# A gated delta-rule block: the triangular product and the scores go ahead of the first block product, and one exponential leaves the norms' chain

## The chip, the cores and the metric

The kernel runs on one core of a Trainium2 chip. The metric is the device time of one execution in microseconds; the time given for a kernel is the median of its runs.

## The reference, cut to what matters

```
x = x + attention(layernorm(x))      # x: 8 batches x 256 tokens x 256
x = x + mixture_of_experts(layernorm(x))

# attention: 16 key heads, 32 value heads, width 128
q, k, v, z = split(x @ W_qkvz);  b, a = split(x @ W_ba)
q, k, v = silu(causal_conv(q, k, v, 4 taps))
beta = sigmoid(b);  g = -exp(A_log) * softplus(a + dt_bias)
q, k = l2norm(q), l2norm(k)
for each token t:                     # state: 128 x 128 for each value head
    state = state * exp(g_t)
    delta = beta_t * (v_t - k_t @ state)
    state = state + outer(k_t, delta)
    o_t = q_t @ state
o = o * rsqrt(mean(o * o over all value heads) + eps) * (1 + norm_w) * silu(z)
out = o @ W_out
```

## The kernel before, in words

The recurrence is computed in chunks. A batch has two chunks of 128 tokens. Inside a chunk the recurrence becomes a triangular system, whose matrix is inverted in three steps: GpSimd inverts the 32x32 blocks on the diagonal, and TensorE joins them to 64x64 and then to 128x128. The inverse then multiplies the scaled values.

The work is a stream of items. One item is one key head (a pass n, 16 of them) and two batches (s, 4 of them), so there are 64 items. `run_stream` calls `slot(it)` once for each item on every engine. A slot is a hand-written order of steps that belong to several items: `it` itself, `before` (the item ahead of it), and `i1`, `i2`, `i3` (the next three). The second argument of a step is the batch of the pair or the column tile. Each engine has its own `slot` with its own order, and each engine runs its instructions in that order. Semaphores tie the engines: `wait(engine, signal, item, k)` lets the engine pass once the signal's count for that item is k.

The steps that matter here, in the order of the data:

- `kq_tile(i3, 0)`, TensorE (L430, `wkq`): the projection to keys and queries. ScalarE `tap_kq` (L836) and VectorE `taps_kq` (L1094, three instructions) make the convolution of it.
- `step1(i2, b)`, TensorE (L522, L524): the scores of two chunks. `decayed(i2, b)`, VectorE (L1089, two instructions), multiplies them by the decays E, which ScalarE makes in `decays` (L804, L806).
- `blocks_out(it.at(2))`, SyncE (L353): the 32x32 diagonal blocks go to DRAM, once both `decayed` are done. `lanes_in(i2)`, ScalarE's queue (L825): they come back, 512 KB, one block for each partition (tile AL).
- `invert(it.at(2))`, GpSimd (L1350, L1354, 62 instructions): the inverses of the blocks.
- `inverses_in(it.at(1))`, SyncE: the inverses go to DRAM (L364, `x_blocks`, 128 KB) and from there into Y (L372, four transfers of 32 KB).
- `diagonal_blocks(i1)`, VectorE (L1201, three transposes): the transposed inverses go into X; it signals `y_dg`. On VectorE these stand behind it: in a slot with s = 0 `weights_kq`, with s = 2 `weights_v` (L1041), and then `scaled_v(it, 1)` (L1139), which writes R0 and signals `r_0`.
- `phase0(it, 0)`, TensorE (L534): the first block product, which waits for `y_dg`. `take_u32` (VectorE L1122), `phase1` (TensorE L543), `take_x10` (VectorE L1130) and `take_y10` (ScalarE L892), `phase2` (TensorE L552) and `phase3` (L562) go on with it.
- `phase4(before, 1)`, TensorE (L573): the inverse, as a triangular matrix, times R0. It waits for `r_0` of the item before. `take_d0` (ScalarE L915), `phase5` (TensorE L582), `take_r1` (VectorE L1148), `phase6` (L591), `phase7` (L601, L603) follow.
- `gated` (VectorE L1159) and `add_heads` (L1179) take the output of a batch; `project_out` (TensorE L653) is the output projection, `add_output` (VectorE L1170) adds it.
- `norms(i2)`, ScalarE: a logarithm (L786) and three exponentials, nk (L790), rq (L792) and rq2 (L794). The third waits for `o_rq`, which VectorE's `add_squares` (L1189) signals.

The waits of the two TensorE steps:

```
phase0:  wait(pe, y_dg, it, 3); wait(pe, a_ab, it, 4); wait(pe, y_3, it, bi)
phase4:  wait(pe, y_3, it, bi + 1); wait(pe, r_0, it, bi + 1); wait(pe, d_1, it, bi)
scaled_v: wait(dve, b_nk, it, 1); wait(dve, v_ev, it, 2); wait(dve, ph4, it, bi)
```

Of the kernel before, what the change touches and what calls it, by code (L numbers as in the profile page):

```python
# [80 lines left out]
def wait(eng, signal, of, k):  # L81
    value = signal.value(of, k)
    if not isinstance(value, int) or value > 0:
        eng.wait_ge(signal.sem, value)
# [14 lines left out]
def block_kernel(nc, x, Wkq, Wv, Wz, Wo, cwkq, cwv, Wba, dt_bias, A_log, norm_w, Wg, W1, W3, W2, sw1, sw3, sw2,  # L99
                 out, g_dram, xd_dram, oe_dram, a_dram, x_dram):  # L100
    with ExitStack() as ctx:
# [189 lines left out]
        with nc.Block() as block:  # L291
# [121 lines left out]
            def _(pe):  # L413
# [102 lines left out]
                def step1(it, bi):  # L516
                    if not it.live:
                        return
                    b = 2 * (it.s % 2) + bi
                    wait(pe, kq_si, it, 2)  # L520
                    wait(pe, a_ab, it, 2 * bi)
                    mm(bank[2][:, :], KQ[:, b, 1, 0:P], KQ[:, b, :, :].rearrange("p a t -> p (a t)"),  # L522
                       start=True, stop=True)
                    mm(bank[3][:, 0:S], KQ[:, b, 1, P:S], KQ[:, b, :, P:S], start=True, stop=True)\  # L524
                        .then_inc(a_pe.sem, 1)

                def phase0(it, bi):
                    if not it.live:
                        return
                    wait(pe, y_dg, it, 3)  # L530
                    wait(pe, a_ab, it, 4)
                    wait(pe, y_3, it, bi)
                    for m in range(4):
                        ins = mm(bank[5][0:64, m * 64:m * 64 + 64], units(X, it, bi)[:, m, 0:64],  # L534
                                 blocks_of(a_units(it)[:, 4 * bi + m, :], 1), start=True, stop=True)
                    ins.then_inc(ph0.sem, 1)

                def phase1(it, bi):
                    if not it.live:
                        return  # L540
                    wait(pe, u_32, it, 2 * bi + 2)
                    for m in range(4):
                        ins = mm(bank[5][0:64, m * 64:m * 64 + 64], U32b[:, m, :],  # L543
                                 blocks_of(units(Y, it, bi)[:, m, :], 1), start=True, stop=True)
                    ins.then_inc(ph1.sem, 1)
# [99 lines left out]
                def project_out(it, bi):  # L645
                    if not it.live:
                        return
                    b = batch(it, bi)
                    wait(pe, wo_sc, it.n, 2)
                    wait(pe, z_mul, it, bi + 1)  # L650
                    for c in range(2):
                        for v in range(2):
                            ins = mm(bank[4][:, c * D:(c + 1) * D], zs[:, v, b * S + c * P:b * S + (c + 1) * P],  # L653
                                     wo[:, v, :], start=(v == 0), stop=(v == 1))
                    ins.then_inc(op_pe.sem, 1)

                def slot(it):
                    before, i1, i2, i3 = it.at(-1), it.at(1), it.at(2), it.at(3)
                    phase0(it, 0)
                    phase4(before, 1)  # L660
                    step1(i2, 0)

                    phase1(it, 0)
                    phase5(before, 1)
                    project_out(before, 0)
                    kq_tile(i3, 0)

                    phase2(it, 0)
                    phase6(before, 1)
                    step1(i2, 1)  # L670
                    v_tile(i1, 0)

                    phase3(it, 0)
                    phase7(before, 1)
                    kq_tile(i3, 1)

                    phase4(it, 0)
                    phase0(it, 1)
                    v_transpose(i1, 0)
                    v_tile(i1, 1)  # L680

                    phase5(it, 0)
                    z_tile(it, 0)
                    phase1(it, 1)
                    project_out(before, 1)

                    phase6(it, 0)
                    phase2(it, 1)
                    v_transpose(i1, 1)
                    z_and_sums(it, before, i3)  # L690

                    phase7(it, 0)
                    phase3(it, 1)
                    k_sums(i3)
# [27 lines left out]
            def _(act):  # L722
# [57 lines left out]
                def norms(it):  # L780
                    if not it.live:
                        return
                    s4 = slice(4 * it.s, 4 * it.s + 4)
                    wait(act, b_bias, it.at(-4), 1)
                    wait(act, kq_ss, it, 1)
                    a(lns[:, :, s4], bank[0][:, 0:8].rearrange("p (a t) -> p a t", a=2), ACT.Ln, bias=epsb[:, 1:2])\  # L786
                        .then_inc(b_ln.sem, 1)
                    wait(act, b_ln, it, 1)
                    wait(act, r_1, it.at(-4), 2)
                    a(nk[:, s4], lns[:, 1, s4], ACT.Exp, scale=0.5).then_inc(b_nk.sem, 1)  # L790
                    wait(act, op_ev, it.at(-4), 4)
                    a(rq[:, s4], lns[:, 0, s4], ACT.Exp, scale=-0.5).then_inc(b_rq.sem, 1)  # L792
                    wait(act, o_rq, it.at(-4), 1)
                    a(rq2[:, s4], lns[:, 0, s4], ACT.Exp, scale=-1.0).then_inc(b_rq.sem, 1)  # L794

# [135 lines left out]
                def slot(it):  # L931
                    before, i1, i2, i3 = it.at(-1), it.at(1), it.at(2), it.at(3)
                    norms(i2)
                    take_d0(before, 1)
                    decays(i2, 0)

                    decays(i2, 1)
                    gates_in(i3)
                    if it.s == 0:
                        weights_z(it.n)  # L940

                    tap_kq(i3, 0)
                    take_y10(it, 0)
                    take_u64(it, 0)
                    take_d1(before, 1)

                    tap_v(i1, 0)
                    take_y3(it, 0)
                    silu_kq(i3, 0)
                    square_o(before, 1)  # L950
                    tap_kq(i3, 1)
                    square_kq(i3, 0)
                    lanes_in(i2)

                    take_d0(it, 0)
                    silu_v(i1, 0)
                    tap_v(i1, 1)

                    silu_kq(i3, 1)
                    square_kq(i3, 1)  # L960
                    silu_z(it, 0)
                    if it.s == 0:
                        weights_kq(it.n + 1)

                    take_d1(it, 0)
                    take_y10(it, 1)
                    take_u64(it, 1)
                    silu_v(i1, 1)
                    silu_z(it, 1)
                    if it.s == 2:  # L970
                        weights_v(it.n + 1)

                    square_o(it, 0)
                    take_y3(it, 1)
                    if i3.live:
                        nc.scalar.preload_act_table_set(EXP_SET)
# [28 lines left out]
            def _(dve):  # L1005
# [197 lines left out]
                def slot(it):  # L1203
                    before, i1, i2, i3 = it.at(-1), it.at(1), it.at(2), it.at(3)
                    bias_j(i2)
                    add_squares(it.at(-2))
                    take_u32(it, 0)
                    add_heads(before, 0)
                    gated(before, 0)

                    take_x10(it, 0)
                    take_r1(before, 1)
                    decayed(i2, 0)
                    add_output(before, 0)

                    taps_kq(i3, 0)
                    scaled_v(it, 0)
                    decayed(i2, 1)
                    if it.s == 0:
                        weights_z(it.n)  # L1220

                    taps_v(i1, 0)

                    taps_kq(i3, 1)
                    take_u32(it, 1)
                    add_heads(before, 1)
                    gated(before, 1)

                    take_r1(it, 0)
                    take_x10(it, 1)  # L1230
                    taps_v(i1, 1)
                    add_output(before, 1)

                    diagonal_blocks(i1)
                    if it.s == 0:
                        weights_kq(it.n + 1)
                    if it.s == 2:
                        weights_v(it.n + 1)

                    scaled_v(it, 1)  # L1240
                    if it.s == 0:
                        weights_o(it.n)
# [555 lines left out]
```

## Time and profile before

| | us |
|---|---|
| median of 3 runs (2289.74 to 2308.17) | 2304.74 |
| the profiled execution | 2287.83 |
| its span, first to last instruction | 2286.1 |
| PE busy in the span | 2076.7 |
| DVE busy | 1489.4 |
| POOL busy | 1317.4 |
| ACT busy | 1249.9 |

PE is TensorE, DVE is VectorE, ACT is ScalarE, POOL is GpSimd, SP is SyncE. The mean granted TensorE clock is 0.949 of full speed over the span. The stream of slots lasts from about 105 to about 2060 us of the span; before it stand the first layer norm and the gates, behind it the experts.

### The profile page before, as it was taken

To read this page: it belongs to the slowest core of one execution; us is meant where nothing else is said; L and a number is where in the kernel's file an instruction comes from. 1 tells how busy PE (TensorE), PEld (TensorE's weight loads), DVE (VectorE), ACT (ScalarE), POOL (GpSimd) and SP (SyncE) were. 2 spreads that over 40 slices of the span, in tenths; PEclk is the share of its full clock that TensorE was granted. 3 is DMA by queue.
4 is the path that set the end of the run, shared out by engine and by line. 5 is a ranking of instruction groups with operands and counts; after the bars stand their busy time and mean duration, and the time that the engine had idled before them with its cause. 6 is when DMAs were issued, how large, how long until landed. Compare 5 with 4: busy or idle time off the path is not lost. (4 is left out here: it accounts for less than half of the span.)

```text
span 2286.1 us, 42386 instructions
## 1 busy us (share of the span) xinstructions
PE 2076.7 (91%) x13240; PEld 1522.5 (67%) x13240; DVE 1489.4 (65%) x2867; ACT 1249.9 (55%) x2731; POOL 1317.4 (58%) x4301
## 2 busy tenths in 40 slices
PE   5599999999999999999999999999999999985894
PEld 2367766777667777777677777677676767774473
DVE  5476776667676667777767677776667777644211
ACT  4466665566556556666665666666565566531121
POOL 2566666666666566666666666666566666630202
PEclk8799999999999999999999999999999999996997
DMA  3222222232222222222222222222222222103124
GB/s 102 61 61 52 60 54 56 52 66 51 53 57 52 57 61 58 55 61 57 55 52 64 55 53 56 56 58 56 59 60 53 55 64 52 42 19 113 55 89 135
DMA packets 267710, 138.80 MB, mean 61 GB/s; under 512 B 215168, under 2 KB 233568, under 8 KB 267360
## 3 DMA queue, kind: packets, MB, share of 16 engines
q1 hardware_dynamic: 240368, 65.31, 12.9%
q10 hardware_dynamic: 25584, 66.59, 10.5%
q0 software_dynamic: 1536, 4.20, 0.6%
q8 instruction: 108, 1.77, 0.3%
q14 instruction: 114, 0.93, 0.1%
HBM read 110.62 MB, written 25.43 MB: 60 GB/s over the span
## 5 line engine op out<-in xcount | busy, mean ns | idle before, releaser
L1350 POOL TENSOR_TENSOR tmpL<-AL,XL 128x60 f32<-128x60 f32 (+24 forms) x1984 | 569.4, 287 | 520.9 <-DMA AL<-a_blocks 370.4
L1354 POOL TENSOR_TENSOR XL<-XL,tmpL 128x60 f32<-128x60 f32 (+24 forms) x1984 | 579.4, 292 | 155.3
L1094 DVE SCALAR_TENSOR_TENSOR cbuf<-bank,ckq,cbuf 128x510 f32<-128x510 f32 (+2 forms) x384 | 286.7, 746 | 93.4 <-ACT cbuf L836 83.1
L1201 DVE STREAM_TRANSPOSE X<-Y 32x256 f32<-32x256 f32 x192 | 83.4, 434 | 349.5 <-DMA Y<-x_blocks 345.4
L1094 DVE SCALAR_TENSOR_TENSOR cbuf<-bank,cv,cbuf 128x510 f32<-128x510 f32 (+2 forms) x384 | 286.1, 745 | 14.1 <-ACT cbuf L863 3.0
L653 PE MATMUL bank<-wo,zs 128*128 128x256 f32 x1024 | 249.4, 386 | 2.0 <-DVE zs L1159 1.9
L1089 DVE TENSOR_TENSOR AB<-E,bank 128x1024 f32<-128x1024 f32 (+1 forms) x256 | 231.7, 946 | 8.2 <-ACT E L806 7.0
L653 PEld LDWEIGHTS bank<-wo,zs 128*128 128x128 f32 x1024 | 184.4, 190 | 27.5 <-issue 2.1
L430 PE MATMUL bank<-xnT,wkq 128*128 128x512 f16 x768 | 189.2, 383 | 0.6 <-DVE cbuf L1094 0.6
L430 PE MATMUL bank<-xnT,wv 128*128 128x512 f16 x768 | 186.6, 379 | 0.0
L836 ACT ACTIVATE cbuf<-bank,ckq 128x512 f32<-128x512 f32 x128 | 87.9, 687 | 175.9 <-PE bank L430 174.8
L534 PE MATMUL bank<-AB,X 128*64 128x64 f32 x1024 | 92.6, 238 | 87.9 <-DVE X L1201 87.9
L863 ACT ACTIVATE cbuf<-bank,cv 128x512 f32<-128x512 f32 x128 | 88.0, 687 | 136.4 <-PE bank L430 136.4
L601 PE MATMUL bank<-AB,D 128*128 128x256 f32 x512 | 160.1, 394 | 0.6 <-ACT D L922 0.6
L522 PE MATMUL bank<-KV 128*128 128x512 f32 x256 | 155.1, 692 | 3.0 <-DVE AB L1089 3.0
L880 ACT ACTIVATE zs<-bank 128x512 f32<-128x512 f32 x128 | 76.3, 596 | 126.0 <-PE bank L637 122.6
L534 PEld LDWEIGHTS bank<-AB,X 128*64 128x64 f32 x1024 | 74.2, 145 | 100.2 <-DVE X L1201 92.3
L804 ACT ACTIVATE E<-GB,biasJ 128x256 f32<-128x256 f32 x256 | 127.1, 496 | 17.5 <-DVE biasJ L1074 14.5
L637 PE MATMUL bank<-xnT,wz 128*128 128x512 f16 x384 | 135.4, 380 | 0.0
L922 ACT ACTIVATE D<-bank 128x256 f32<-128x256 f32 x128 | 49.0, 383 | 147.0 <-PE bank L591 145.5
L430 PEld LDWEIGHTS bank<-xnT,wkq 128*128 128x128 f16 x768 | 75.5, 99 | 74.3 <-issue 3.9
L430 PEld LDWEIGHTS bank<-xnT,wv 128*128 128x128 f16 x768 | 75.1, 98 | 70.2
(183 smaller groups left out, 4285.6 us busy)
## 6 DMA issues: line engine op xcount, KB each, us to landing
AL<-a_blocks ACTq DMA_DIRECT2D x64, 512.0 KB
GB<-g_rows ACTq DMA_DIRECT2D x63, 512.0 KB, 4.8
a_blocks<-AB SPq DMA_DIRECT2D x256, 32.0 KB, 1.6
x_blocks<-XL SPq DMA_DIRECT2D x64, 128.0 KB, 6.4
Y<-x_blocks SPq DMA_DIRECT2D x256, 32.0 KB, 2.0
AB<-in_W SPq DMA_DIRECT2D x12, 352.0 KB, 4.0
wst<-in_Wkq SPq DMA_DIRECT2D x16, 256.0 KB, 2.6
wst<-in_Wv SPq DMA_DIRECT2D x16, 256.0 KB, 2.5
```

Source lines behind the costliest of these rows:

```text
L430: ins = mm(out_, w[:, wh, kc, cols], xnT[:, xh, kc, blk * 512:(blk + 1) * 512], start=(i == 0), stop=(i == len(steps) - 1))
L522: mm(bank[2][:, :], KQ[:, b, 1, 0:P], KQ[:, b, :, :].rearrange("p a t -> p (a t)"), start=True, stop=True)
L534: ins = mm(bank[5][0:64, m * 64:m * 64 + 64], units(X, it, bi)[:, m, 0:64], blocks_of(a_units(it)[:, 4 * bi + m, :], 1), start=True, stop= ...
L601: mm(bank[4][:, v * S:(v + 1) * S], D0[:, bi, v * P:(v + 1) * P], AB[:, 2 * batch(it, bi) + v, 0:S], start=True, stop=False)
L637: ins = mm(bank[1][:, :], w[:, kc, P:2 * P], xnT[:, xh, kc, it.s * 512:(it.s + 1) * 512], start=(i == 0), stop=(i == 5))
L653: ins = mm(bank[4][:, c * D:(c + 1) * D], zs[:, v, b * S + c * P:b * S + (c + 1) * P], wo[:, v, :], start=(v == 0), stop=(v == 1))
L804: a(E[:, bi, v, 0:S], GB[:, it.s % 2, 2 * bi + v, :], ACT.Exp, bias=biasJ[:, v, t:t + 1])\
L863: a(cbuf[:, 1, :, :].rearrange("p b t -> p (b t)"), bank[1][:, :], ACT.Copy, scale=cv[:, vt, 3:4]).then_inc(v_w3.sem, 1)
L1089: v_.tensor_tensor(o, e, kk, ALU.mult).then_inc(a_ab.sem, 1)
L1094: ins = v_.scalar_tensor_tensor(out=c, in0=ps[:, :, 0:S - d], scalar=taps[:, 3 - d:4 - d], in1=c, op0=ALU.mult, op1=ALU.add)
L1350: g_.tensor_tensor(t, a_blk[:, j, j + 1:BLK].unsqueeze(1).to_broadcast([P, k, m]), XL[:, r, 0:k, j].unsqueeze(2).to_broadcast([P, k, m]), ...
L1354: ins = g_.tensor_tensor(o, o, t, ALU.subtract)
```

## The change

Three edits, none of which adds or removes an instruction. On TensorE `phase0(it, 0)` goes from the head of the slot to behind `step1(i2, 0)`, and `phase1(it, 0)` goes from ahead of `phase5(before, 1)` to behind `project_out(before, 0)`. On VectorE `take_u32(it, 0)` goes behind `gated(before, 0)`, and `take_x10(it, 0)` behind `add_output(before, 0)`. On ScalarE the exponential rq2 becomes a step of its own, `norm_squares(i2)`, which stands behind the decays and `gates_in(i3)`.

```diff
@@ TensorE, slot @@
                     before, i1, i2, i3 = it.at(-1), it.at(1), it.at(2), it.at(3)
-                    phase0(it, 0)
                     phase4(before, 1)
                     step1(i2, 0)
-
-                    phase1(it, 0)
+                    phase0(it, 0)
+
                     phase5(before, 1)
                     project_out(before, 0)
+                    phase1(it, 0)
                     kq_tile(i3, 0)
@@ ScalarE, norms @@
                     a(rq[:, s4], lns[:, 0, s4], ACT.Exp, scale=-0.5).then_inc(b_rq.sem, 1)
+
+                def norm_squares(it):
+                    if not it.live:
+                        return
+                    s4 = slice(4 * it.s, 4 * it.s + 4)
                     wait(act, o_rq, it.at(-4), 1)
                     a(rq2[:, s4], lns[:, 0, s4], ACT.Exp, scale=-1.0).then_inc(b_rq.sem, 1)
@@ ScalarE, slot @@
                     decays(i2, 1)
                     gates_in(i3)
+                    norm_squares(i2)
@@ VectorE, slot @@
                     bias_j(i2)
                     add_squares(it.at(-2))
-                    take_u32(it, 0)
                     add_heads(before, 0)
                     gated(before, 0)
-
-                    take_x10(it, 0)
+                    take_u32(it, 0)
+
                     take_r1(before, 1)
                     decayed(i2, 0)
                     add_output(before, 0)
+                    take_x10(it, 0)
```

## Rows read from the trace of the kernel before

**Rows 1.** The page, busy time, share of the span and instructions of each engine.

```profile
PE 2076.7 (91%) x13240; PEld 1522.5 (67%) x13240; DVE 1489.4 (65%) x2867; ACT 1249.9 (55%) x2731; POOL 1317.4 (58%) x4301
```

**Rows 2.** PE's waits, 200 to 2000 us: us in total, times, longest.

```profile
PE bank L534 <- DVE X L1201: 67.0, 47, 3.0
PE bank L573 <- issue: 8.2, 20, 0.5
```

**Rows 3.** PE in order of time, a slot with s = 2: start, duration.

```profile
1276.63 0.68 PE L534 MATMUL bank<-AB,X 128*64 128x64 f32 x8 [0.62 <-DVE X L1201]
1277.24 0.71 PE L573 MATMUL bank<-R,Y 128*128 128x128 f32 x4
1277.79 1.02 PE L522 MATMUL bank<-KV 128*128 128x512 f32 x2
...
1279.18 0.68 PE L543 MATMUL bank<-Y,U32b 128*64 128x64 f32 x8
...
1280.33 1.89 PE L653 MATMUL bank<-wo,zs 128*128 128x256 f32 x8
1282.06 1.46 PE L430 MATMUL bank<-xnT,wkq 128*128 128x512 f16 x6
```

**Rows 4.** DVE in order of time, where two slots begin.

```profile
1215.43 0.35 DVE L1139 TENSOR_SCALAR R<-KV,nk 128x256 f32<-128x256 f32 x1
...
1245.38 1.37 DVE L1201 STREAM_TRANSPOSE X<-Y 32x256 f32<-32x256 f32 x3 [5.54 <-DMA Y<-x_blocks]
1246.78 0.69 DVE L1041 SCALAR_TENSOR_TENSOR wkq<-wst,wkq 128x512 f16<-128x512 f32 x1
1247.38 0.40 DVE L1139 TENSOR_SCALAR R<-KV,nk 128x256 f32<-128x256 f32 x1
```

**Rows 5.** PE in order of time, the same two slots (s = 0, s = 1).

```profile
1215.46 1.11 PE L534 MATMUL bank<-AB,X 128*64 128x64 f32 x8 [1.63 <-DVE X L1201]
...
1222.29 1.46 PE L430 MATMUL bank<-xnT,wkq 128*128 128x512 f16 x6
...
1246.80 0.68 PE L534 MATMUL bank<-AB,X 128*64 128x64 f32 x8 [1.27 <-DVE X L1201]
1247.88 0.68 PE L573 MATMUL bank<-R,Y 128*128 128x128 f32 x4 [0.40 <-issue]
...
1252.70 1.46 PE L430 MATMUL bank<-xnT,wkq 128*128 128x512 f16 x6
```

**Rows 6.** ACTq, SPq and POOL in order of time, slot from 1215.46.

```profile
1232.08 0.53 ACTq L825 DMA_DIRECT2D AL<-a_blocks  x1
...
1233.14 0.38 SPq L364 DMA_DIRECT2D x_blocks<-XL  x1
...
1241.60 0.24 POOL L1350 TENSOR_TENSOR tmpL<-AL,XL 128x31 f32<-128x31 f32 x1 [6.08 <-DMA AL<-a_blocks]
```

**Rows 7.** SPq, ACTq, POOL and DVE in order of time, slot from 1307.66.

```profile
1324.91 1.15 SPq L364 DMA_DIRECT2D x_blocks<-XL  x1
...
1327.14 0.53 ACTq L825 DMA_DIRECT2D AL<-a_blocks  x1
...
1337.66 0.24 POOL L1350 TENSOR_TENSOR tmpL<-AL,XL 128x31 f32<-128x31 f32 x1 [10.56 <-DMA AL<-a_blocks]
...
1338.33 1.36 DVE L1201 STREAM_TRANSPOSE X<-Y 32x256 f32<-32x256 f32 x3 [4.03 <-DMA Y<-x_blocks]
```

**Rows 8.** Busy times (instructions) of PE, PEld, DVE, ACT, POOL; PEclk, DMA share, GB/s.

```profile
1215.40:1218.80 3.40, 3.34 (x14) 2.55 (x15) 2.63 (x8) 1.18 (x5) 2.69 (x10) 0.54 0.00 0
```

**Rows 9.** DVE in order of time, slot from 1215.46.

```profile
1220.12 0.31 DVE L1130 STREAM_TRANSPOSE X<-bank 32x128 f32<-32x128 f32 x1 [1.62 <-PE bank L543]
1220.83 0.48 DVE L1148 SCALAR_TENSOR_TENSOR R<-KV,nk,bank 128x256 f32<-128x256 f32 x1 [0.41 <-PE bank L582]
...
1222.96 0.87 DVE L1170 SCALAR_TENSOR_TENSOR xacc<-bank,rq,xacc 128x256 f32<-128x256 f32 x2
```

**Rows 10.** Who waited for whom, whole span: us in total, times, longest.

```profile
ACT rq L794 <- DVE ssO L1189: 58.7, 47, 3.6
```

## The prediction

> **What bounds the kernel now.** I read the engines' busy times first. TensorE is busy 91% of the span and no other engine over 65% [rows 1], so the time can fall only where TensorE stands still or runs at its low clock. TensorE's waits come next: of its idle time in the stream nearly all is one wait, `phase0(it, 0)` for the transposes of L1201, 67.0 us in 47 of the 58 slots between 200 and 2000 us, 1.43 us each [rows 2]. The reader should see that it stands at the head of the slot, the place that the change rearranges.
>
> Then I read that place in order of time on both engines. VectorE waits 5.54 us for the transfer into Y, runs the three transposes (to 1246.75), then L1041 in this slot, and only then L1139, `scaled_v(before, 1)`, which ends at 1247.78 [rows 4]. TensorE starts `phase0` at 1246.80, 0.05 us after the transposes, and `phase4(before, 1)` at 1247.88, 0.10 us after L1139 [rows 5]. The profile calls those last 0.40 us "issue", but the code says that phase4 waits for `r_0`, and the 0.10 us fit it. There are 20 such entries [rows 2], in the slots that follow one with a weight step.
>
> What makes the transfer late? Followed forward from a slot's start: `kq_tile(i3, 0)`, taps, the second `decayed`, the blocks to DRAM, AL issued at 1232.08 and in use at 1241.60 [rows 6], then Y, and the transposes end at 1246.75 [rows 4], 5.15 us after AL. The next slot starts there. So the stream turns in a loop that passes from the head of one slot through `kq_tile(i3, 0)` and AL to the head of the next: what delays that `kq_tile` delays the next slot in full. From L430's start at 1222.29 to AL's issue are 9.8 us, and I found the same 9.8 in most slots (10.8 to 11.2 in about one in five), with or without a stall ahead of it.
>
> **The head of TensorE's slot.** phase0 moves behind phase4 and step1. What the new first step waits for is R0, and L1139 stands on VectorE behind the very transposes that phase0 waited for. The stall doesn't go; it ends later. In a slot with even s L1139 ends at 1215.78 [rows 4]; with 0.10 us to TensorE the slot starts at 1215.88 where it started at 1215.46 [rows 5], 0.42 later. From then on the steps up to `kq_tile(i3, 0)` are the same set: in order of time 0.61 for phase0, 0.55 for phase4, 1.39 for step1, 1.15 for phase1 and phase5, 1.73 for project_out, 5.43 in all [rows 3]. So L430 starts 0.42 later. In a slot with odd s it starts at 1252.70 now [rows 5]; after the change at 1247.88 + 5.43 = 1253.31, 0.61 later, since phase0 no longer fills the time in which L1041 and L1139 run. The mean is 0.52 us for each stalled slot: 47 of them [rows 2] give 24 us, and with the few outside that stretch 26 us. In the other slots R0 is there before TensorE is free, and the order costs nothing.
>
> **What comes back.** SyncE's store x_blocks and ScalarE's load AL run at the same time. In the slot from 1215.46 the store is issued 1.06 us behind AL [rows 6], and the transposes end 5.15 us after AL is in use. In the slot from 1307.66 the store is issued 2.23 us ahead of AL; AL then takes 10.5 us (1327.14 to 1337.66) instead of 9.5, but the transposes end at 1339.69, 2.03 us after it [rows 7]. The second order is 2.1 us shorter on the loop. I counted it in 15 of the stream's slots, every time the store was issued ahead of AL; in 12 of them TensorE doesn't stall at the next head, in 3 for under 0.6 us. The store follows GpSimd, which follows the AL of the slot before, so against the new start it moves earlier by the added 0.42 or 0.61, while AL's place is fixed by the start. Of the slots in today's slow order 7 miss the fast one by under 0.65 us; I take 8 more slots in the fast order. A slot in the slow order lasts as long as the loop, 5.43 [rows 3] + 9.79 [rows 5, 6] + 9.52 [rows 6] + 5.15 = 29.9 us at full clock, 30.4 after the change. In the fast order TensorE's own work is the bound: 1246.80 to 1276.63, less the waits of 0.62 and 0.40, 28.8 us [rows 3, 5]. So 1.6 us come back, and the 0.52 in the slot behind it isn't added: 8 x 2.1 = 17 us. The bounds are none and, with every second slot in that order (16 more), 34.
>
> **The clock.** Behind the stall of 1.63 us TensorE was granted 0.54 of full speed, 1.2 GHz for nearly all of that stretch [rows 8], and L430 started 6.83 us after the slot's start instead of 5.43 [rows 3, 5]: 1.4 us. I found this in 24 of the slots from 190 to 1960 us: 2 of the 20 slots in which TensorE stood still for under 1 us at the head (both waits together), 8 of 19 with 1 to 2 us, 14 of 18 with more. The added 0.52 moves slots up in this list. I take four more slots at 1.5, 6 us; none is the lower bound, and twenty more (every stalled slot), 30 us, the upper.
> The Trainium skill ("TensorE: Matmul & The Clock Gate", section "Part 1: The HAM clock gate") says that the low clock is the default and that activity releases it, so that waits between groups of matmuls are paid a second time; by that rule the longer wait would be charged in every stalled slot, and the change would come out 30 us slower than without it. The trace agrees as to the direction and not as to every slot: 24 drops for some 47 stalls. It makes a rival below.
>
> **VectorE's order.** bias_j, add_squares, add_heads and gated now run while TensorE does phase4 and step1, which costs nothing. `take_x10(it, 0)` moves behind take_r1, decayed(i2, 0) and add_output, and `phase2` waits for it. Counted from phase5's end: take_r1 0.1 later, 3.0 us to the end of L1170 (1220.83 to 1223.83), 0.31 for L1130 [rows 9], together 3.4. TensorE meanwhile does project_out (1.73), phase1 (0.61) and kq_tile (1.39), 3.7 [rows 3]. The cover is 0.3 us thick; the value is zero, and the bound, if VectorE starts that row 0.3 late in every slot, some 0.1 x 64 = 6 us. It is behind kq_tile, so the loop isn't touched. phase1's own cover is 2.3 us of phase5 and project_out for two transposes (before: 1.9 us of phase4 and step1). Below zero nothing: no TensorE wait for L1122 or L1130 stands in the list of waits but 0.2 us.
>
> **ScalarE.** rq2 waits 58.7 us in 47 slots for L1189 [rows 10], and take_d0 stands behind it. But take_d0 needs phase4, which ends later than that wait in the old order and about with it in the new. In its new place rq2 runs before tap_kq, where ScalarE is idle for 2 us. Value zero, at best 4 us gained in slots where D comes late. No transfer is passed by it but the load of the gates, which was ahead of it and gets issued up to 0.2 us sooner.
>
> **The sum.** 26 - 17 + 6 = +15 us. Against the profiled execution's 2287.8 that is 2303; it was 17 us below the median of the runs shown, so against the median 2304.7 it is 2320 us.
>
> **Rivals.** (a) Nothing comes back: the order of the two transfers stays as it is, or the sooner store only makes AL longer. It decides at the head of the slot: as soon as L1139 ends after TensorE is free. Price 26 us, and with ten more slots at the low clock 15: 2346 us, slower by 1.8%. For it: 39 of the slow slots have more than 0.65 us between the two issues. Against it: the fast order came every time the store led. With the rule of the skill at its full, 26 + 30, it is 2361.
> (b) Much comes back: the two orders alternate, sixteen more fast slots. 26 - 34 and the clock unchanged: 2297 us. For it: GpSimd's lateness after a fast slot puts the next in the slow order, so alternation is the most there can be, and a drop of the clock in an odd slot already brings a near tie.
> (c) The change does what its order suggests: if R0 were there in time, phase4 and step1, 1.9 us, would cover the stall of 1.43, and the stream would lose most of its 67 us and some low clock: about 2235 us. Against it stands VectorE's order in [rows 4]; only if L1139 ran ahead of L1201 could this be.
> (d) phase2's cover fails by much, 0.4 us in each slot: +25 on the sum, 2345.
>
> **Chances.** Forecast (a return of about half) 0.48, (a) with the clock 0.24, (b) 0.18, (c) 0.05, (d) 0.05. Changes under about 1% (2281.7 to 2327.8) can't be told from none by a measurement of this kernel. Forecast and (b) lie within it save for a part of the forecast with more clock loss (0.08), and a little of (b) below. Faster by over 1%: 0.08; within: 0.56; slower: 0.36. The range runs from (b) less 8 us of the small terms, 2289, to (a) at 2346.
>
> **What would show it.** Right, if TensorE's longest group of waits moves from L534 <- L1201 to L573 <- L1139 (or "issue" at L573) with about the same count and more than 80 us; if L534 has none; if the slot's first L573 starts 0.1 us after L1139; if L430 starts 5.4 us after that; if the store leads AL in some 23 slots. Wrong, if L573 starts before L1201 ends, if the time between slots falls, or if L552 appears in the waits.

## The result, and the profile after

The changed kernel takes 2319.04 us (median of 19 runs, 2308.85 to 2330.94), the kernel before 2298.69 us (median of 19). The ratio is 1.0073, with a 95% interval of 1.0052 to 1.0094: slower by 0.7%. The profiled execution took 2320.75 us, its span is 2319.0 us. The time of the kernel before differs by up to 0.9% from one group of runs to another (2285.8 to 2305.9 us), so below each kernel is compared by its ratio to the kernel before that ran beside it.

The page's busy times (share of the span, instructions), to be read against [rows 1], show that the work is the same and the span is not:

```profile
span 2319.0 us, 42386 instructions
...
PE 2086.6 (90%) x13240; PEld 1518.4 (65%) x13240; DVE 1476.4 (64%) x2867; ACT 1243.3 (54%) x2731; POOL 1317.3 (57%) x4301
```

TensorE's waits in the changed kernel from 200 to 2000 us (us in total, times, longest), against [rows 2]:

```profile
PE bank L573 <- issue: 84.7, 36, 3.7
PE bank L582 <- ACT D L920: 4.9, 10, 0.8
PE bank L552 <- DVE X L1136: 0.2, 1, 0.2
```

The 67.0 us at L534 are gone from the list, and 84.7 us stand at L573 instead (before, the two lines together had 75.2 us). The wait has moved to the new first step of the slot and grown. The profile calls it "issue", as it called the 0.40 us of [rows 5]; VectorE's rows say what it is. Here are TensorE, VectorE and then SyncE, ScalarE's queue and GpSimd of the changed kernel in order of time (start, duration), two slot heads, to be read against [rows 4 to 7] and [rows 9]:

```profile
1226.72 1.05 PE L473 MATMUL bank<-onesc,cbuf 128*128 128x1 f32 x8
1230.43 1.20 PE L573 MATMUL bank<-R,Y 128*128 128x128 f32 x4 [2.66 <-issue]
...
1233.90 0.68 PE L534 MATMUL bank<-AB,X 128*64 128x64 f32 x8
...
1237.49 1.47 PE L430 MATMUL bank<-xnT,wkq 128*128 128x512 f16 x6
1238.89 0.68 PE L552 MATMUL bank<-X,AB 128*64 128x64 f32 x8
...
1261.69 0.68 PE L573 MATMUL bank<-R,Y 128*128 128x128 f32 x4 [0.95 <-issue]
```

```profile
1228.58 1.36 DVE L1207 STREAM_TRANSPOSE X<-Y 32x256 f32<-32x256 f32 x3 [6.50 <-DMA Y<-x_blocks]
1229.98 0.35 DVE L1145 TENSOR_SCALAR R<-KV,nk 128x256 f32<-128x256 f32 x1
...
1238.40 0.31 DVE L1136 STREAM_TRANSPOSE X<-bank 32x128 f32<-32x128 f32 x1
...
1259.24 1.36 DVE L1207 STREAM_TRANSPOSE X<-Y 32x256 f32<-32x256 f32 x3 [4.19 <-DMA Y<-x_blocks]
1260.63 0.69 DVE L1047 SCALAR_TENSOR_TENSOR wkq<-wst,wkq 128x512 f16<-128x512 f32 x1
1261.24 0.35 DVE L1145 TENSOR_SCALAR R<-KV,nk 128x256 f32<-128x256 f32 x1
```

```profile
1246.36 0.38 SPq L364 DMA_DIRECT2D x_blocks<-XL  x1
1248.65 1.93 SPq L372 DMA_DIRECT2D Y<-x_blocks  x4
...
1247.29 0.53 ACTq L830 DMA_DIRECT2D AL<-a_blocks  x1
...
1258.56 0.24 POOL L1356 TENSOR_TENSOR tmpL<-AL,XL 128x31 f32<-128x31 f32 x1 [10.00 <-DMA AL<-a_blocks]
```

The reader is to see three things. First, L573 starts 0.10 us after L1145 (R0) ends, at both heads: 1230.33 to 1230.43 and 1261.59 to 1261.69. In the first, TensorE could have run phase4 but for R0, and the three transposes that stand ahead of R0 on VectorE were themselves waiting for Y. In the second L1047 stands between them as well, so TensorE starts 1.09 us behind the transposes. Second, phase0 (L534) waits for nothing any more. The transposes aren't done any sooner after Y; the step ahead of phase0 has now waited for them in its place. Third, the store x_blocks was issued ahead of AL here (1246.36 against 1247.29), landed in 2.3 us, and the transposes ended at 1260.60, 2.04 us after AL was in use (1258.56), as in [rows 7].

In the slot from 1261.69, which ran at full clock, the store was issued behind AL again:

```profile
1277.03 0.53 ACTq L830 DMA_DIRECT2D AL<-a_blocks  x1
...
1281.52 0.38 SPq L364 DMA_DIRECT2D x_blocks<-XL  x1
```

The clock of the changed kernel in the stall and behind it (busy times and instructions of PE, PEld, DVE, ACT, POOL; PEclk; DMA), against [rows 8]:

```profile
1227.80:1230.40 2.60, 0.00 (x0) 0.00 (x0) 1.73 (x5) 1.28 (x4) 2.06 (x7) 0.96 0.39 110
1230.40:1233.80 3.40, 3.37 (x8) 2.03 (x8) 1.39 (x5) 2.08 (x7) 2.71 (x9) 0.53 0.08 31
```

TensorE stood still for 2.66 us and then ran at 1.2 GHz, so L430 began 7.06 us after L573 instead of 5.49 as in the slots at full clock.

Counted over the same 58 slots (the fifth to the sixty-second), from the timeline, with three of the experiments below beside it; e2 is a kernel that is as fast as the kernel before:

| | before | e2 | after | e12 | e9 |
|---|---|---|---|---|---|
| us from one slot's start to the next | 30.86 | 31.06 | 31.26 | 32.36 | 31.02 |
| slots whose head waits over 0.15 us | 47 | 42 | 37 | 58 | 58 |
| slots in which the store leads AL | 14 | 18 | 27 | 0 | 10 |
| slots at whose head the low clock cost over 0.45 us | 23 | 30 | 28 | 39 | 0 |

(For e9 the wait is counted with the products that fill it.) Each column is one execution. The two profiled executions are 33 us apart and the medians 20 us, because the one before (2287.83 us) lies below all 19 runs; the stream holds 58 x 0.40 = 23 us of the 33. In the changed kernel nearly every second slot is free of a wait and most of the others stand still for 2 to 3.7 us. Of the 28 slots that fell to the low clock, 24 had stood still for over 2 us, and of the 27 under 1 us none fell.

From 210 to 1960 us the granted clock was 1.2 GHz for 96 us before and for 120 us after. These single traces don't show a difference between the two orders: in e2 it was 126 us, and in e1 (below too), which is as slow as the changed kernel, 113 us. The mean granted clock over all runs was 0.945 for e1 and 0.945 for the kernel before that ran beside it; the changed kernel's 19 runs have 0.944, and the kernel before has 0.944 to 0.947 in its groups.

The low clock and the order of the two transfers go together. In the changed kernel AL is issued 17.0 us after the slot's start where the clock fell at the head and 15.3 us where it did not (medians), and the store, which follows GpSimd, is then the first. All 27 slots in which the store leads ran at the low clock. Behind them 7 heads waited; behind the 31 slots in which AL leads all 31 did. Before the change it was the same: 13 of the 14 slots in which the store led had fallen, 3 of the heads behind them waited, and all 44 behind the others.

### The profile page after: what moved, and what is told of

The parts are those of the page before. It is cut to its first block and busy times, and to the rows that moved or that the text cites. A ratio compares the mean times of both kernels' runs of the same rounds, so it can differ in the third digit from the quotient of the medians.

```text
span 2319.0 us, 42386 instructions
## 1 busy us (share of the span) xinstructions
PE 2086.6 (90%) x13240; PEld 1518.4 (65%) x13240; DVE 1476.4 (64%) x2867; ACT 1243.3 (54%) x2731; POOL 1317.3 (57%) x4301
## 5 line engine op out<-in xcount | busy, mean ns | idle before, releaser
L430 PE MATMUL bank<-xnT,wkq 128*128 128x512 f16 x768 | 190.3, 384 | 1.1 <-DVE cbuf L1100 1.1
L430 PE MATMUL bank<-xnT,wv 128*128 128x512 f16 x768 | 186.6, 379 | 0.0
L573 PE MATMUL bank<-R,Y 128*128 128x128 f32 x512 | 92.8, 309 | 100.0 <-issue 98.1
L573 PEld LDWEIGHTS bank<-R,Y 128*128 128x128 f32 x512 | 79.6, 210 | 111.3 <-issue 100.4
L1128 DVE STREAM_TRANSPOSE U32b<-bank 32x128 f32<-32x128 f32 x256 | 79.2, 309 | 107.8 <-PE bank L534 101.0
L430 PEld LDWEIGHTS bank<-xnT,wv 128*128 128x128 f16 x768 | 75.2, 98 | 70.2
```

Of the source, the lines that this page charges most:

```text
L430: ins = mm(out_, w[:, wh, kc, cols], xnT[:, xh, kc, blk * 512:(blk + 1) * 512], start=(i == 0), stop=(i == len(steps) - 1))
L573: ins = mm(bank[7][:, v * P:(v + 1) * P], units(Y, it, bi)[:, 2 * v, :], R0[:, v * P:(v + 1) * P], start=True, stop=True)
```

## The experiments

**e1 and e2: which half of the change is it?** e1 takes rq2 back into the norms, e2 is the kernel before with only rq2 moved.

```diff
 e1, against the changed kernel, ScalarE
-                def norm_squares(it):
...
-                    norm_squares(i2)
 e2, against the kernel before, ScalarE
+                def norm_squares(it):
...
+                    norm_squares(i2)
```

> The changed order on TensorE and VectorE alone; rq2 stands in the norms again. Theory (TensorE's head waits for R0, which VectorE writes behind the diagonal blocks): as the changed kernel within 0.3%, so 0.6 to 0.9% slower than before, L573 the wait at the head. Rival (the moved exponential delays ScalarE and is the cause of the loss): equal to the kernel before.

> The moved exponential alone; TensorE and VectorE as before. Theory: no change, within 0.3% of the kernel before. Rival (it costs or gives something of its own): 0.7% slower, or some 4 us faster by the slots in which D comes late.

e1: 1.0073 (1.0044 to 1.0103), 2316.26 us; in the trace L573 waits 80.7 us in 37 slots. e2: 0.9995 (0.9973 to 1.0016), 2297.57 us. The loss is in the order of TensorE and VectorE, and the moved exponential changes nothing that can be measured.

**e10: is it phase0's place?** Everything of the change stays except the first line.

```diff
-                    phase4(before, 1)
-                    step1(i2, 0)
                     phase0(it, 0)
+                    phase4(before, 1)
+                    step1(i2, 0)
```

> The changed kernel with phase0(it, 0) alone back at the head of TensorE's slot; phase1 stays behind project_out, VectorE's and ScalarE's orders stay changed. Theory (the loss is phase0's place behind the wait for R0): phase0 again runs while R0 is written, so the time is that of the kernel before within 0.3%. Rival (the later phase1, take_u32 or take_x10 cost something): between the two kernels or as slow as the changed one.

0.9993 (0.9971 to 1.0015), 2284.67 us against 2285.82 us beside it. Slots last 30.75 us, 46 wait at the head, in 15 the store leads. The later phase1, take_u32 and take_x10 cost nothing that can be measured while phase0 stands at the head; the loss hangs on phase0 standing behind the wait for R0.

**e3 and e4: is it R0 behind the transposes?** One move on VectorE, on the changed kernel (e3) and on the kernel before (e4).

```diff
+                    scaled_v(it, 1)
                     diagonal_blocks(i1)
...
-                    scaled_v(it, 1)
```

> The changed kernel with scaled_v(it, 1) ahead of diagonal_blocks(i1) and of the weight steps on VectorE, so that R0 is there when the slot begins. Theory: phase4 and step1 (1.94 us) then run under the wait for the transposes; the loop from head to head loses up to 1.94 us of its 29.9 and falls below TensorE's own 28.8 us, so 1.5 to 2 us of each of some 60 slots go: 2180 to 2230 us, 3 to 5% faster than before, L573 without a wait. Rival (what slows the changed kernel is the order itself, the later take_x10 and phase1, or the clock): 2310 to 2330 us.

> The kernel before with the same one move of scaled_v. Theory: phase0 still waits for the transposes at the head, so the stall stays; only the 0.47 us between phase0 and phase4 in the slots with odd s goes, 27 x 0.47 = 13 us less with a few us of clock: 2280 to 2290 us, 0.4 to 0.8% faster. Rival (the place of scaled_v is worth much by itself): over 2% faster.

e3: 0.9647 (0.9610 to 0.9683), 2219.46 us. e4: 0.9947 (0.9926 to 0.9967), 2290.12 us. e3 lies in its range, and e4 gains 0.5% of the 0.4 to 0.8% expected, 0.1 us above its range in time. The same move is worth 0.5% on the kernel before and 4.2% on the changed one: the new order on TensorE pays only with it. TensorE's waits in e3, 200 to 1900 us:

```profile
PE bank L653 <- DVE zs L1165: 29.1, 48, 1.6
PE bank L534 <- DVE X L1207: 4.7, 11, 0.8
```

and a slot head of e3, TensorE and then VectorE:

```profile
1234.14 1.05 PE L473 MATMUL bank<-onesc,cbuf 128*128 128x1 f32 x8
1235.06 0.69 PE L573 MATMUL bank<-R,Y 128*128 128x128 f32 x4
...
1236.97 0.68 PE L534 MATMUL bank<-AB,X 128*64 128x64 f32 x8
```

```profile
1229.55 0.34 DVE L1145 TENSOR_SCALAR R<-KV,nk 128x256 f32<-128x256 f32 x1
1234.88 1.37 DVE L1207 STREAM_TRANSPOSE X<-Y 32x256 f32<-32x256 f32 x3 [4.98 <-DMA Y<-x_blocks]
```

R0 is written 5.2 us before it is needed, phase4 and step1 run while VectorE still transposes, and phase0 finds X ready. The wait at the head has shrunk from 84.7 us to 4.7 us, and slots last 29.64 us. The larger part of the gain comes with the clock, which hardly fell any more once the stalls were gone: the mean granted clock is 0.970 in e3 and 0.945 in the kernel before beside it. As an estimate from these numbers, 126 us of 2299 were lost to the low clock before and 67 of 2219 in e3, 59 of the 80 us.

**e8: the weight steps between the transposes and R0.**

```diff
                     diagonal_blocks(i1)
+                    scaled_v(it, 1)
                     if it.s == 0:
                         weights_kq(it.n + 1)
...
-                    scaled_v(it, 1)
```

> The changed kernel with scaled_v(it, 1) directly behind diagonal_blocks(i1), ahead of weights_kq and weights_v. Theory (the head waits for R0, and in slots with odd s for L1047 ahead of it too): slots with odd s start 0.65 us sooner after the transposes, 0.42 instead of 1.08 behind; 29 x 0.65 = 19 us less, part of which the order of the transfers takes back: 2300 to 2312 us. Rival (the weight steps cost nothing there): 2319 us.

1.0044 (1.0028 to 1.0061), 2317.56 us against 2305.90 us beside it. By its ratio that is 0.3% or 7 us less than the changed kernel, which would put it within the range, but the two intervals overlap, and in time it lies above the range and next to the rival's 2319 us. The runs don't decide between the two. What the trace shows is that the difference between the slots goes: the waits are 42 us in slots with odd s and 42 us in the others, where the changed kernel has 70 and 17, and the slots in which the store leads, 18 instead of 27, are spread evenly.

**e12: does the order of the two transfers give anything back?** SyncE holds the store until ScalarE's step behind the issue of AL is done.

```diff
                     wait(sp, l_inv, it, 1)
                     seen()
+                    wait(sp, d_0, it.at(-1), 1)
+                    seen()
```

> The changed kernel in which SyncE holds the store x_blocks until ScalarE's step behind the issue of AL (take_d0(it, 0)) is done, so that AL leads in every slot; where the store was later than that anyway nothing changes. Theory (slots in which the store leads give back 1.6 us and an added wait each, and there are 27 of 58 in the changed kernel): that return is gone, the stall stands at every head: 2335 to 2365 us, as in the rival without a return of the prediction. Rival (the order of the two transfers gives nothing): 2319 us.

1.0450 (1.0401 to 1.0498), 2389.49 us. AL leads in all 58 slots, all 58 stand still at the head, and slots last 32.36 us. The rival that the order of the transfers gives nothing is excluded. The cost is above the range that I expected, 1.1 us for each slot of the stream (64 us) in the traces and 3.7% by the ratios. Of the 64 us some 27 are the clock, which was at 1.2 GHz for 174 us in e12 and for 120 us in the changed kernel. The hold itself makes the transfers no later than they are in the changed kernel where AL leads: from AL's issue to the end of the transposes are 14.7 us in e12, and in the changed kernel 15.1 us where AL leads and 12.3 us where the store does (medians). SyncE and then ScalarE's queue in one of its slots:

```profile
1427.64 0.38 SPq L366 DMA_DIRECT2D x_blocks<-XL  x1
1434.89 1.78 SPq L374 DMA_DIRECT2D Y<-x_blocks  x4
...
1425.43 0.53 ACTq L832 DMA_DIRECT2D AL<-a_blocks  x1
```

The store needs 7.25 us here until SyncE may issue the loads of Y, and 2.29 us in the changed kernel's slot above, where it was issued ahead of AL.

**e6: the other way round, the store always first.** On the kernel before, AL is issued later on ScalarE's queue and waits for the inverses that the store takes.

```diff
-                    lanes_in(i2)
-
                     take_d0(it, 0)
                     silu_v(i1, 0)
+                    lanes_in(i2)
...
+                    wait(act, l_inv, it.at(-1), 1)
                     wait(act, l_st, it, 16 * NQ)
```

> The kernel before with AL issued later on ScalarE's queue (behind silu_v(i1, 0)) and only when the inverses are ready that the store x_blocks takes, so that the store is issued about with AL or ahead of it in every slot. AL is issued some 3 us later in most slots. Theory (in that order the transposes end 3.1 us sooner after AL): 3.0 more, 3.1 less, AL itself 1.0 longer, so 0.3 to 0.9 us more in each slot, 2310 to 2355 us. Rival (the order of the two transfers gives nothing back): 3 us more in most slots, over 2440 us.

1.0761 (1.0734 to 1.0788), 2479.66 us: my number was missed by far, and the result lies where the rival had it, over 2440 us. The store leads in 57 of 58 slots, and the transposes end 2.0 us after AL in them, which is the half of the theory that the run was to test. But the wait that I added closed a loop of its own, which I had overlooked. AL now waits for GpSimd's last inversion, and that waited for the AL before. GpSimd's first and last step on one AL, and the next issue of AL:

```profile
1220.35 0.24 POOL L1351 TENSOR_TENSOR tmpL<-AL,XL 128x31 f32<-128x31 f32 x1 [8.38 <-DMA AL<-a_blocks]
...
1242.94 0.21 POOL L1355 TENSOR_TENSOR XL<-XL,tmpL 128x8 f32<-128x8 f32 x1
```

```profile
1210.13 0.53 ACTq L826 DMA_DIRECT2D AL<-a_blocks  x1
...
1243.32 0.53 ACTq L826 DMA_DIRECT2D AL<-a_blocks  x1
```

10.2 us of transfer (1210.13 to 1220.35), 22.8 us of inversions and 0.2 us to the next issue make 33.2 us from one AL to the next, and slots last 33.6 us. So the total doesn't decide for the rival either: with this loop in it, it says nothing on the order of the transfers; e12 does.

**e7 and e9: what does the low clock cost?** Seven products whose result is overwritten run on TensorE ahead of the wait for R0, in e7 in slots with odd s (`before.s` even), in e9 in all.

```diff
-                    wait(pe, r_0, it, bi + 1)
                     wait(pe, d_1, it, bi)
+                    if bi == 1 and it.s % 2 == 0:
+                        for i in range(7):
+                            mm(bank[7][:, 0:P], ident[:, :], ident[:, :], start=True, stop=True)
+                    wait(pe, r_0, it, bi + 1)
 e9
+                    if bi == 1:
```

> The changed kernel with seven idle products (128x128 each, some 1.9 us, their result is overwritten) between phase4's other waits and its wait for R0, in slots with odd s alone, where TensorE stands still for 2 to 3.7 us in the changed kernel. Theory (part of the loss is the low clock after a longer stall): the stall itself stays where R0 puts it, but TensorE is busy in most of it, fewer of these slots fall to 1.2 GHz, and 1.6 us of each that doesn't come back: 2275 to 2310 us, up to 2% faster than the changed kernel in spite of added work. Rival (the clock plays no part): 2319 us or more.

> The changed kernel with the seven idle products ahead of the wait for R0 in every slot, not in those with odd s alone. In e7 the slots that were filled fell to the low clock 4 times in 28, but the stalls moved into the others. Theory (a stall is paid a second time by the clock): TensorE has 28.8 + 1.9 us of work in each slot, the loop 30.4, so 30.7 to 30.9 us for a slot against 31.26 in the changed kernel, with under 10 drops: 2285 to 2310 us, as fast as or faster than the changed kernel with 115 us of useless products in it. Rival (the clock plays no part): the added work lies partly outside the stalls, 2340 us or more.

e7: 1.0102 (1.0067 to 1.0137), 2331.55 us, on the rival's side and not the gain that I expected. The filled slots did stay at full clock: 4 of 28 fell, with 16.6 us of waits, where 23 of 29 had fallen with 70.5 us. But the alternation changed sides. The unfilled slots now waited 50.3 us in 24 and fell 20 times, where they had waited 16.8 us in 8 and fallen 6 times. So which slots stand still isn't fixed by the slot alone. It hangs on the one ahead of it: behind a slot in which the store led 1 of 20 heads waited, behind the others 35 of 38. TensorE in e7, a filled head, where the products take 1.64 us:

```profile
1207.88 1.81 PE L573 MATMUL bank<-ident 128*128 128x128 f32 x14
1209.52 0.61 PE L576 MATMUL bank<-R,Y 128*128 128x128 f32 x4
```

e9: 1.0062 (1.0037 to 1.0087), 2303.41 us, within the range in time, though the kernel before took 2285.82 us beside it. Slots last 31.02 us, a little above the 30.7 to 30.9 expected, and none fell to the low clock. The stretch from 200 to 2000 us in e9 (columns as in [rows 8]):

```profile
200.00:2000.00 1800.00, 1763.79 (x12179) 1316.71 (x12180) 1260.06 (x2394) 1083.17 (x2391) 1154.70 (x3832) 1.00 0.24 56
```

The changed kernel has 0.97 there. With 64 x 1.64 = 105 us of useless products e9 is as fast as the changed kernel, by the ratios. The 120 us at 1.2 GHz are gone, of which a half, 60 us, is what full speed saves. The other 45 us, an estimate by difference, ran inside the stalls.

**e5 and e11: how far does it go?** In e3 project_out waits for `gated`, which stands behind the transposes as R0 did. e5 moves it ahead of them, and e11 also moves take_x10.

```diff
 e5, against e3, VectorE
-                    add_heads(before, 0)
-                    gated(before, 0)
...
                     scaled_v(it, 1)
+                    add_heads(it, 0)
+                    gated(it, 0)
                     diagonal_blocks(i1)
 e11, against e5
-                    add_output(before, 0)
                     take_x10(it, 0)
+                    add_output(before, 0)
```

> The kernel with scaled_v ahead (e3), and add_heads(it, 0) and gated(it, 0) moved ahead of diagonal_blocks as well, from the head of the next slot. In e3 the longest wait of TensorE is project_out for L1165, 29.1 us in 48 slots. Theory (what stands behind the transposes on VectorE waits for AL and Y, whatever it is): that wait goes too, some 0.5 us of each slot: 2180 to 2205 us, 1 to 2% faster than e3. Rival (the loop through AL bounds e3 by now): no faster than e3, and TensorE waits for L1207 at L534 instead.

> The fastest kernel so far (e5) with take_x10(it, 0) one step sooner, ahead of add_output(before, 0). In e5 phase2 waits for it, 16.9 us in 29 slots. Theory: that wait goes, 0.3 us of a slot: 2185 to 2198 us. Rival (something else ends last at the same place): 2200 us or more.

e5: 0.9549 (0.9522 to 0.9576), 2202.22 us. e5 lies in its range. e11: 0.9509 (0.9470 to 0.9548), 2173.06 us, where the kernel before took 2285.82 us; that is below the range expected, which was set beside a kernel before of 2305.90 us. On that scale its ratio gives 2193 us, within the range. e5 against e3 is a gain of 1.0% by the ratios; of e11 against e5 the ratios say 0.4% with overlapping intervals, while slots last 28.93 us instead of 29.32. TensorE's waits in e11, 200 to 1900 us:

```profile
PE bank L582 <- ACT D L920: 5.3, 9, 1.3
PE bank L534 <- DVE X L1207: 3.6, 10, 0.8
PE bank L653 <- DVE zs L1165: 1.3, 5, 0.3
PE bank L552 <- DVE X L1136: 1.0, 1, 1.0
```

Little is left to wait for: a slot is nearly TensorE's own 28.8 us. This is the fastest kernel of the study, 4.9% faster than the kernel before.

## Why the prediction was right, and where its sizes were off

**The head of the slot.** Right, and shown. The stall sits at L573, 0.10 us behind L1145, as worked out; L430 follows 5.49 us later at full clock (5.43 forecast); phase0 doesn't wait, and phase2 for 0.2 us. e10 shows that nothing else of the change matters, e3 that R0 behind the transposes is the reason. From the end of the transposes to L430, in stalled slots at full clock, 5.48 us became 5.99 with even s and some 5.95 became 6.6 with odd s: 0.5 and 0.65 us more, where 0.42 and 0.61 were forecast. The 26 us that they add up to were not measured alone.

**What comes back.** That something comes back is right: e12, without it, is 3.7% slower than the changed kernel. How it comes wasn't. I had the store move earlier by 0.42 or 0.61 us and AL's place fixed by the slot's start. In the trace AL's place moves: it is issued 1.7 us later in a slot at the low clock, and every one of the 27 slots in which the store leads is such a slot. So the return and the clock aren't two terms that can be added; the first follows the second. The size of one such slot was off too. From AL's issue the transposes end 2.8 us sooner (12.3 instead of 15.1 us), not 2.1, but AL is 1.7 us later, so 1.1 us are left; and such slots last 30.8 us on average, not the 28.8 that I took for a slot in the fast order. Their number was too small: I took eight more, and there are thirteen more (27 instead of 14, or nine more than e2's 18). The kernel came near the alternation of rival (b), whose time it didn't have: (b) left the clock unchanged, and here the return came in slots whose clock had fallen. The share of slots that wait fell from 47 to 37, while I expected about the same count.

**The clock.** Four more slots at 1.5 us, 6 us, were forecast, and no such growth can be seen. 28 slots fell in the changed kernel and 26 in e1; 23 fell before, but 30 in e2, which is as fast. By the mean granted clocks of e1 and of the kernel before beside it, 0.945 both, the clock's share of the loss is about 1 us. Nor are the prediction's counts for the kernel before quite met: over these 58 slots the clock fell in 3 of 23 with under 1 us, 10 of 21 with 1 to 2 us and 10 of 14 with more, so the long stalls fell less often than its 14 of 18.

**The sum.** Forecast were 26 - 17 = 9 us net for the head and the return and 6 for the clock, 15 in all; measured are 0.73% of 2298.7, 17 us. TensorE's waits at the head (L534 and L573) rose from 75.2 us before and 73.8 in e2 to 84.7 after and 80.7 in e1, by some 7 to 11 us. 5.50 instead of 5.43 us from a slot's start to L430 make another 4 us over 58 slots. That the net of head and return came out near 9 us is in part luck, since the return has another cause and another price than the sum gave it. The remaining few us can't be placed from single traces.

**The rule on the clock.** The Trainium skill ("TensorE: Matmul & The Clock Gate", section "Part 1: The HAM clock gate") says that the low clock is the default and activity releases it. e9 agrees: useless products in the stalls kept the clock at 1.00 of full speed. Taken for every stall, as the prediction did for its upper bound, the rule would have given 30 us more. The trace agrees for the long stalls alone: of the changed kernel's 25 slots that stood still for over 2 us 24 fell, of its 37 stalled slots 28, and the mean granted clock is that of the kernel before.

**VectorE's and ScalarE's order.** Both at zero: e10 and e2 confirm it within 0.3%.

**The rivals.** (a), nothing comes back, is what e12 builds, and it costs more than the 26 + 15 us that I gave it: without the return the kernel before would have been slower too, since 14 of its slots have it. (c), R0 in time, is e3: 70 us were forecast, 80 us came, the larger part of them from the clock, which (c) had as the smaller one.

**What stays open.** Why the changed kernel waits in slots with odd s and hardly in the others is argued, not shown. In slots with odd s TensorE starts 1.14 us behind the transposes, in the others 0.49; the longer stalls end in the low clock, the low clock puts AL behind the store, and the next head is then free. e8 takes away the weight steps that stand in these slots alone, and the waits then spread evenly, which fits. e7 shows that the side can be changed by TensorE's work too.

## What to carry to other kernels

A step that is moved to the head to cover a wait covers it only if its own inputs don't come from behind the same wait. Look up who writes each input and what stands ahead of that writer in its engine's order; here the cure was one line on VectorE, worth 4.2% on the changed order and 0.5% on the old one. And when a stage of a loop through transfers moves, ask in which order they will be issued next to each other, and what sets it: here a fall of the clock delayed one of them, and so gave part of its own cost back. Terms that are coupled like this can't be sized one by one.

## What the runs showed of the hardware

A store of 128 KB that was issued 0.9 us ahead of a load of 512 KB on the other queue landed in 2.3 us. The same store issued 2.2 us behind it took 7.25 us, until 0.5 us after the load was in use (1434.43 to 1434.89 in e12). The load lost little by it: from its issue to its use were 10.3 us in the median where the store led and 9.5 us where it did not (changed kernel). In the kernel's code the store has rows of 128 bytes and the load rows of 4096. The Trainium skill ("DMA: Bandwidth & Descriptors", section "Queues, rings and completion order") says that each DMA engine takes turns between its queues packet by packet; the times agree with turns in which the small rows move little, but no run here shows the turns themselves.

Work can be added to TensorE at no cost in time where it keeps the clock up: e9 does 105 us more work than the changed kernel in the same time, at 1.00 instead of 0.97 of full speed in the stream.

One execution doesn't size the clock's part: two kernels that are equally fast, the kernel before and e2, had 96 and 126 us at 1.2 GHz in the stream of their traces.
